# One fused two-layer network: the last routed expert's result is stored before the shared chunks, its rows are gathered at a given pace, and the order tables around it are rewritten

### What does this kernel compute?

```python
h = silu(einsum('ecd,edh->ech', xe, w1)) * einsum('ecd,edh->ech', xe, w3)      # layer 0, routed
out = einsum('ech,ehd->ecd', h, w2) * buf_w.reshape(E, cap, 1)
y = zeros((N + 1, DIM)).at[buf_tok].add(out.reshape(E * cap, DIM))[:N]
z = silu(xf @ sw1) * (xf @ sw3) @ sw2                                          # layer 0, shared
...
x = einsum('bti,bio->bto', x, W[cat_ids]) + b[cat_ids][:, None, :]             # layer 1, matrix of the item
...
h = layernorm(x, ln1_g, ln1_b)                                                 # layer 1, attention
qkv = (h @ Wqkv).reshape(Bb, Tt, H, 3 * hd)
...
probs = softmax(where(causal, einsum('bqhd,bkhd->bhqk', q, k) / sqrt(hd), -1e9))
attn = einsum('bhqk,bkhd->bqhd', probs, v).reshape(Bb, Tt, d) @ Wproj
```

### Which lines change?

The last routed part's down products come directly after its own up units, ahead of the tail (the tail has 20 steps on TensorE in place of 23). Its result is stored in three pieces, each after the copy of its own rows. Of the 24 gathers of the first three items, 21 wait for a semaphore that TensorE raises at a named step (all but the first of the first item and the last of the other two). The FIRST tables have new positions for the tail of 20 steps, and in them the first item's scores stand ahead of the second item's normalisation and projections.

```diff
@@ -808,7 +808,7 @@
                         yield "split_w", (j + 1, i)
                 if j + 1 < E0:
                     yield "load_xe", j + 1
-            if pt >= NPT - 1:
+            if pt == TAIL - 1 or pt >= NPT - 1:
                 if late:
                     yield "split_h", late
                 late = None
@@ -819,15 +819,19 @@
                 yield "turn_xe", (parts[nxt][0] - 1, 1)
             elif nxt < NPT:
                 yield "split_x", nxt
-            if pt > NSH:
+            if pt > NSH and pt != TAIL:
                 yield "down", (pt - 1, 0)
             if turning:
                 yield "turn_xe", (parts[nxt][0] - 1, 2)
-            if pt > NSH:
+            if pt > NSH and pt != TAIL:
                 for u in range(1, down_pairs(pt - 1)):
                     yield "down", (pt - 1, u)
                 if not shared(pt - 1):
                     yield "store", parts[pt - 1][0] - 1
+            if pt == TAIL - 1:
+                for u in range(down_pairs(pt)):
+                    yield "down", (pt, u)
+                yield "store", parts[pt][0] - 1
             if pt < NPT and j < SH:
                 yield "split_w", (j + 1, 2)
                 if j + 1 + NW0 <= SH:
@@ -853,6 +857,12 @@
         for step, a in experts0_order():
             if step == "load_w":
                 sp_load_w(e, a)
+            elif step == "store" and a == E0 - 1:
+                for u in range(down_pairs(NSH + a)):
+                    w = len(down_tiles(NSH + a, u))
+                    e.wait_ge(s_down_out, down_at[NSH + a, u] + 1)
+                    e.dma_start(done0[a * CAP0 + 2 * u * P:a * CAP0 + (2 * u + w) * P, :].rearrange("(s p) d -> p s d", p=P),
+                                res[:, a % 2, 2 * u:2 * u + w, :]).then_inc(s_res_out[a % 2], 16)
             elif step == "store":
                 e.wait_ge(s_down_out, down_done(NSH + a))
                 e.dma_start(done0[a * CAP0:(a + 1) * CAP0, :].rearrange("(s p) d -> p s d", p=P),
@@ -1220,23 +1230,24 @@
 
 
     PE_FIRST = (
-        (14, "x_turn", 0), (15, "matrix", 0), (17, "norm_turn", 0), (18, "qk", 0, 0), (18, "qk", 0, 1),
-        (20, "turn_qk", 0, 0), (20, "turn_qk", 0, 1), (20, "v", 0), (20, "x_turn", 1), (23, "matrix", 1),
-        (23, "tail_done", 0), (23, "norm_turn", 1), (23, "scores", 0, 0, 0), (23, "scores", 0, 0, 1), (23, "scores", 0, 0, 2),
-        (23, "qk", 1, 0), (23, "qk", 1, 1))
+        (9, "x_turn", 0), (10, "matrix", 0), (12, "norm_turn", 0), (13, "qk", 0, 0), (13, "qk", 0, 1),
+        (15, "turn_qk", 0, 0), (15, "turn_qk", 0, 1), (16, "v", 0), (17, "x_turn", 1), (18, "matrix", 1),
+        (20, "tail_done", 0), (20, "scores", 0, 0, 0), (20, "scores", 0, 0, 1), (20, "scores", 0, 0, 2),
+        (20, "norm_turn", 1), (20, "qk", 1, 0), (20, "qk", 1, 1))
     DVE_FIRST = (
-        (20, "combine", 0, 0), (22, "combine", 0, 1), (26, "matrix", 0), (26, "norm", 0, 0), (26, "scale", 0, 0),
-        (29, "casts", 0), (29, "values_begin", 0), (29, "combine", 1, 0), (31, "qk", 0, 0), (31, "qk", 0, 1),
-        (31, "combine", 1, 1), (34, "split", 0, 0), (34, "split", 0, 1), (38, "matrix", 1), (38, "norm", 1, 0),
-        (38, "scale", 1, 0), (38, "tail_done", 0), (38, "values_begin", 1), (38, "row_max", 0, 0, 0),
-        (38, "row_max", 0, 0, 1), (38, "row_max", 0, 0, 2), (38, "qk", 1, 0), (38, "qk", 1, 1))
+        (11, "combine", 0, 0), (13, "combine", 0, 1), (18, "casts", 0), (18, "matrix", 0), (18, "norm", 0, 0),
+        (18, "scale", 0, 0), (24, "qk", 0, 0), (24, "qk", 0, 1), (25, "combine", 1, 0), (25, "values_begin", 0),
+        (27, "split", 0, 0), (27, "split", 0, 1), (28, "combine", 1, 1), (32, "matrix", 1), (32, "norm", 1, 0),
+        (32, "scale", 1, 0), (34, "tail_done", 0), (34, "row_max", 0, 0, 0),
+        (34, "row_max", 0, 0, 1), (34, "row_max", 0, 0, 2), (34, "values_begin", 1), (34, "qk", 1, 0), (34, "qk", 1, 1))
     ACT_FIRST = (
-        (16, "x_turn", 0), (20, "norm_turn", 0), (25, "split", 0, 0), (25, "split", 0, 1), (25, "v", 0), (25, "x_turn", 1), (25, "tail_done", 0), (25, "norm_turn", 1), (25, "exp", 0, 0, 0),
-        (25, "exp", 0, 0, 1), (25, "exp", 0, 0, 2))
+        (14, "x_turn", 0), (18, "norm_turn", 0), (21, "split", 0, 0), (21, "split", 0, 1), (24, "v", 0), (24, "x_turn", 1),
+        (24, "tail_done", 0), (24, "exp", 0, 0, 0), (24, "exp", 0, 0, 1), (24, "exp", 0, 0, 2), (24, "norm_turn", 1))
     POOL_FIRST = (
-        *((0, "got", 0, t, k) for t in range(TB) for k in range(K0)), *((0, "got", 1, 0, k) for k in range(K0)),
-        (0, "blocks", 0), (0, "norm", 0, 0), *((0, "got", 1, 1, k) for k in range(K0)), (0, "rows", 0), (0, "qk", 0, 0), (0, "qk", 0, 1),
-        *((0, "got", 2, t, k) for t in range(TB) for k in range(K0)), (0, "norm", 1, 0), (0, "qk", 1, 0),
+        *((0, "got", 0, t, k) for t in range(TB) for k in range(K0)), (0, "blocks", 0),
+        (0, "got", 1, 0, 0), (0, "got", 1, 0, 1), (0, "norm", 0, 0), (0, "got", 1, 0, 2), (0, "got", 1, 0, 3),
+        (0, "got", 1, 1, 0), (0, "got", 1, 1, 1), (0, "got", 1, 1, 2), (0, "rows", 0), (0, "qk", 0, 0), (0, "qk", 0, 1),
+        (0, "got", 1, 1, 3), *((0, "got", 2, t, k) for t in range(TB) for k in range(K0)), (0, "norm", 1, 0), (0, "qk", 1, 0),
         (0, "qk", 1, 1), (0, "blocks", 1))
     SP_FIRST = (
         (0, "weights", 0), (0, "weights", 1), (0, "stack", 0, 0), (0, "stack", 0, 1),
@@ -1386,12 +1397,27 @@
         e.wait_ge(s_var[j], b + 1)
         e.tensor_tensor(rs[:, j, :], ve[:, j, :], nhalf[:, :], ALU.pow).then_inc(s_rs[j], 1)
 
+    def tail_unit(pt, n):
+        return units_before(pt) + n + 1
+
+    first_gots = {
+        (0, 1): (s_lin_ps, tail_unit(TAIL, 1)), (0, 2): (s_gate_ps, tail_unit(TAIL + 1, 0)),
+        (0, 3): (s_lin_ps, tail_unit(TAIL + 1, 0)), (0, 4): (s_gate_ps, tail_unit(TAIL + 1, 1)),
+        (0, 5): (s_lin_ps, tail_unit(TAIL + 1, 1)), (0, 6): (s_down, down_at[TAIL, 0] + 1),
+        (0, 7): (s_down, down_at[TAIL, 1] + 1),
+        (1, 0): (s_down, down_at[TAIL + 1, 0] + 1), (1, 1): (s_down, down_at[TAIL + 1, 1] + 1),
+        (1, 2): (s_lin_ps, tail_unit(TAIL + 3, 0)), (1, 3): (s_gate_ps, tail_unit(TAIL + 3, 1)),
+        (1, 4): (s_lin_ps, tail_unit(TAIL + 3, 1)), (1, 5): (s_xn_turned, 1), (1, 6): (s_down, down_at[TAIL + 2, 0] + 1),
+        (2, 0): (s_lin_ps, tail_unit(TAIL + 4, 1)), (2, 1): (s_v_ps, 1), (2, 2): (s_down, down_at[TAIL + 3, 0] + 1),
+        (2, 3): (s_x1_turned, 2), (2, 4): (s_xc_ps, 2), (2, 5): (s_down, down_at[TAIL + 4, 0] + 1),
+        (2, 6): (s_down, down_at[TAIL + 4, 1] + 1)}
+
     def pool_attn(e):
         e.wait_ge(s_zero, 2)
         e.wait_ge(s_ready, 2 + K1)
         e.wait_ge(s_xe_turned, 3 * E0)
         for q in range(2):
-            e.wait_ge(s_res_out[q], 16 * (E0 // 2))
+            e.wait_ge(s_res_out[q], 16 * (E0 // 2 + (2 if q == (E0 - 1) % 2 else 0)))
         for step, b, d in rounds(POOL_FIRST, POOL_ROUND, POOL_LAST):
             if step == "blocks" and b == 0:
                 e.memset(KS0[:, :, :, :].bitcast(F32), 0.0).then_inc(s_blocks, 1)
@@ -1407,6 +1433,8 @@
                     e.wait_ge(s_comb, TB * K0 * (b - NGA + 1))
                 if b >= 3:
                     e.wait_ge(s_smax, 3 * NG * (b - 3) + GOT_PACE[t * K0 + k])
+                elif (b, t * K0 + k) in first_gots:
+                    e.wait_ge(*first_gots[b, t * K0 + k])
                 e.indirect_dma_start(
                     got0[:, b % NGA, t, k, :], None, done0,
                     bass.IndirectOffsetOnAxis(ap=slot0[:, TB * b + t, k:k + 1], axis=0)).then_inc(s_got0[b % NGA * TB + t], 16)
```

### What did one profiled run look like?

One profiled execution on the slowest core, in us unless ns is written; L12 is line 12 of the kernel. 1 busy time (PEld: TensorE's weight loads), 2 busy tenths in 40 slices (PEclk: granted clock), 3 DMA queues, 4 the chain that ended last, 5 costly groups with the idle time before them and its releaser, 6 DMA issues.

```text
span 1528.6 us, 26383 instructions
## 1 busy us (share of the span) xinstructions
PE 1400.2 (92%) x9265; PEld 1191.2 (78%) x9265; DVE 1063.3 (70%) x2514; ACT 898.7 (59%) x2092; POOL 651.6 (43%) x624
## 2 busy tenths in 40 slices
PE   7987799999999997789999999999729999999997
PEld 5765799999999996558777677677618888888886
DVE  2998577777777775667887888886435666666654
ACT  5775345555555552258887887888616465465452
POOL 0222344434444313454556656654344445345333
PEclk9997999999999998899999999999759999999999
DMA  6421256666655633547667677566423343234212
GB/s 175 140 79 37 65 152 177 175 176 184 170 168 169 181 94 106 100 83 125 139 127 139 111 122 142 110 116 96 107 74 92 86 107 71 56 102 96 43 22 28
DMA packets 134323, 173.53 MB, mean 114 GB/s; under 512 B 21461, under 2 KB 106272, under 8 KB 134192
## 3 DMA queue, kind: packets, MB, share of 16 engines
q1 hardware_dynamic: 106032, 119.89, 30.9%
q0 software_dynamic: 28160, 51.96, 17.8%
HBM read 107.28 MB, written 42.08 MB: 98 GB/s over the span
## 4 chain that ended last, share of the span: by engine, by line
PE 72%; DVE 9%; issue 6%; DMA 6%; ACT 2%; POOL 2%; another core or an unknown queue 2%; SPq 1%; POOLq 0%; DVEq 0%; ACTq 0%
PE banks L929 33%; PE banks L1949 8%; PE banks L1437 5%; PE banks L1480 4%; PE banks L1951 4%; DMA xe<-pooled,idx 4%; PE banks L1533 3%; PE banks L991 2%; PE banks L451 2%; PE banks L1493 2%; PE banks L1454 2%; PE banks L1495 1%; PE banks L1925 1%; PE banks L1547 1%
## 5 line engine op out<-in xcount | busy, mean ns | idle before, releaser
L929 PE MATMUL banks<-hi_x,hi_w 128*128 128x320 f32 (+1 forms) x832 | 290.8, 349 | 18.0 <-issue 10.5
L929 PE MATMUL banks<-lo_x,hi_w 128*128 128x320 f32 (+1 forms) x832 | 288.3, 347 | 0.0
L929 PE MATMUL banks<-hi_x,lo_w 128*128 128x320 f32 (+1 forms) x832 | 288.0, 346 | 0.0
L870 POOL DMA_INDIRECT xe<-pooled,idx x160 | 159.7, 998 | 234.2 <-DVE hidden L964 104.0
L1584 ACT ACTIVATE PN<-banks,smax 128x256 f32<-128x256 f32 (+1 forms) x512 | 180.5, 442 | 12.8 <-DVE smax L1690 12.8
L929 PEld LDWEIGHTS banks<-hi_x,hi_w 128*128 128x128 f32 x832 | 159.8, 192 | 33.8 <-issue 17.7
L1949 PE MATMUL banks<-down_w,hi_h 128*128 128x512 f32 x512 | 184.4, 402 | 0.0
L1410 POOL DMA_INDIRECT got<-done,slot x128 | 125.5, 981 | 134.5 <-DVE smax L1690 70.1
L1910 POOL DMA_INDIRECT out<-X,tab x64 | 100.1, 1565 | 187.0 <-DVE X L2014 173.4
L929 PEld LDWEIGHTS banks<-hi_x,lo_w 128*128 128x128 f32 x832 | 159.7, 192 | 13.9
L929 PEld LDWEIGHTS banks<-lo_x,hi_w 128*128 128x128 f32 x832 | 160.1, 192 | 12.6 <-issue 0.2
(11 more groups left out here) (194 smaller groups left out, 3299.4 us busy)
## 6 DMA issues: line engine op xcount, KB each, us to landing
w<-in_L_ffn_w SPq DMA_DIRECT2D x96, 256.0 KB
done<-res SPq DMA_DIRECT2D x32, 640.0 KB
BIG<-in_L_ffn_W SPq DMA_DIRECT2D x16, 1024.0 KB
QS<-parts_qk SPq DMA_DIRECT2D x96, 128.0 KB
KS<-parts_qk SPq DMA_DIRECT2D x96, 128.0 KB
mask<-in_c_masks SPq DMA_DIRECT2D x16, 257.0 KB, 2.9
pooled<-XF SPq DMA_DIRECT2D x16, 256.0 KB, 3.2
WS<-in_L_cond_W SPq DMA_DIRECT2D x16, 256.0 KB
```

The costliest lines, as they stand in the source:

```text
L870: e.indirect_dma_start(xe[:, n % NXE, i, :], None, pooled, bass.IndirectOffsetOnAxis(ap=idx0[:, n * NS0 + i:n * NS0 + i + 1], axis=0)).the ...
L929: last = e.matmul(o, a[i], b[j], start=start and k == 0, stop=stop and k == 2, skip_group_check=True)
```

### How long did it take before?

| | |
|---|---|
| time, median of 3 runs | 1528.45 us (1522.48 to 1532.55) |
| span of the profiled execution | 1528.6 us |
| TensorE busy | 1400.2 us (92%) |
| VectorE busy | 1063.3 us (70%) |
| ScalarE busy | 898.7 us (59%) |
| GpSimd busy | 651.6 us (43%) |
| chain that ended last, by engine | PE 72%, DVE 9%, issue 6%, DMA 6% |
| 566.3 to 648 us, TensorE busy in these 81.7 us | 63.5 us |
| 593.4 to 606.9 us, granted TensorE clock | 0.62 |
| 690 to 900 us, TensorE busy in these 210 us | 203.6 us |

### What did the forecast say?

The prediction took a chain of latencies at the handover from layer 0 to layer 1, not TensorE's throughput, as the bound. About 6 us from an earlier start plus 6 from the stop made 12, giving 1516 us, range 1506 to 1527.

### What happened to the run time?

The kernel needs nearly the same time, 0.31% less.

| | before | after |
|---|---|---|
| time, median of 20 runs | 1529.70 us (1522.48 to 1536.45) | 1525.03 us (1520.18 to 1529.50) |
| ratio, 95% interval | | 0.9969 (0.9958 to 0.9980) |
| span of the profiled execution | 1528.6 us | 1525.8 us |
| TensorE busy | 1400.2 us | 1399.8 us |
| granted TensorE clock over the second item's eight products of q and k (650.11 to 654.20 us before, 643.63 to 649.58 after) | 0.88 | 0.61 |

The change is worth 4.7 us (0.0031 of 1529.7), where 12 were forecast. The two profiled executions reach the end of layer 0 at slightly different times, so I count from a landmark that lies ahead of everything changed: the start of VectorE's last product of the gate and linear halves of the last routed part, 562.75 us before and 564.20 us after. A number with a plus sign is a distance from the kernel's own landmark.

What follows compares the result with a forecast made beforehand.

Steps and rivals of the forecast that it cites:

- the rounds behind the first scores are only shifted: Behind the first item's scores: TensorE's 18 idle us leave room, so later rounds only shift and the gain carries through.
- The last routed product ends 5.5 us earlier: End of layer 0: one part's up units no longer precede the last routed down products, which end about 5.5 us earlier.
- The store costs 1 to 2 us less: Between last copy and first gather, 5.1 us for a 640 KB store: most stored ahead, so 1 to 2 us less.
- The pace (the waits of 21 gathers for named steps of TensorE) costs 1 us: First item's eight gathers: 1.26 us each against about 1.37 per half unit of TensorE, so about 1 us lost.
- The pace breaks the burst and removes most of the 8 us stop: After the first item's gathers: TensorE's 8.0 us stop fell into their burst; pacing removes most of it, not surely all.
- Nothing to wait for in the 8 us: After the gathers, before the first item's turn: TensorE stood still 8.0 us with nothing in the profile to wait for.
- The first item is turned 11 to 14 us earlier, and keeps its 41 us to the end of the stacking: First item's chain: turn, at 606.82 before, comes 11 to 14 us earlier; from it to the stacking transfers' end stays 41 us.
- The way to the other side, a stop with another cause that is paid twice (1537 us): At the gathers: the stop stays, gathers also wait behind TensorE, later items come late; 8 us paid again, 1537 us.

### Why was the prediction wrong: the chain came 12 us earlier, and the next item's turn gave half of it back?

**The main cause.** The change makes the first item's chain 12.5 us faster up to its first scores. It then loses 6.4 us between these scores and the turn of the second item's q and k, and another 1.8 us behind that turn. In the two profiled executions 4.3 us are left, in the medians of 20 runs 4.7. (These distances, and every time with a plus sign below, are counted from one landmark in each kernel, the start of VectorE's last product of the gate and linear halves of the last routed part.) The 6.4 us are lost by one swap in the order tables: the second item's normalisation turn now stands behind the first item's scores on TensorE and behind its exponentials on ScalarE. With that swap alone undone the kernel took 0.9937 of the time before, against 0.9969 with it. The swap alone, put into the kernel before, made it slower, 1.0043 (1.0025 to 1.0060). With the gathers' waits for TensorE taken out (these waits are the pace), the kernel took 0.9935 with the swap undone and 0.9977 with it. In these three pairs the swap costs 4.9, 6.6 and 6.4 us; the intervals of the first pair just touch (0.9916 to 0.9958 and 0.9958 to 0.9980), the other two pairs are clear of each other. With the swap undone the whole change is worth 9.6 us (6.4 to 12.9), most of the 12 that were forecast.

**How the swap costs.** TensorE's timeline of the changed kernel, from the first scores on:

```profile
636.95 0.37 PE L1480 MATMUL banks<-causal,ident_b 128*128 128x256 bf16 x1 [7.63 <-DMA KS<-parts_qk]
...
639.09 1.05 PE L451 MATMUL banks<-ident,xn 128*128 128x128 f32 x4
643.63 5.95 PE L1561 MATMUL banks<-wqkv,hT 128*128 128x512 f32 x8 [3.48 <-ACT hT L1640]
```

The second item's normalised rows had been ready since 633.3 us, but they are turned only behind the scores, at 639.1. The turned rows were there at 640.1. ScalarE takes its steps in the order of its table, so its copy of them stood behind the first item's maximum, a table load of 1.28 us and eight exponentials of 2.6 us; it began at 642.4 and ended at 643.5. q and k then start 6.7 us behind the scores' beginning, where the kernel before needed 2.1: 4.5 us. Of these, 2.3 us are the wait for ScalarE; the rest is the turn and the copy themselves, which the kernel before had done ahead of its scores. No run moved the turn on one of the two engines alone. The Trainium skill, page "ScalarE: Activation LUTs", section "What ACT_TABLE_LOAD costs", puts the load at about 1283 ns and a drain at about 1380 ns. By that the trace agrees on the load (1.28 us); a drain behind it is not to be seen, the first exponential starts 0.02 us later, and here the measurement decides.

The other 1.9 us of the 6.4 lie between the start of q and k and their turn (9.25 us against 7.40). The eight products of q and k took 5.95 us in place of 4.09, at a granted clock of 0.61 over them against 0.88. TensorE had stood for 7.6 us waiting for the stacking transfers, and from 638 to 648 us its granted clock was 0.50, the 1.2 GHz level. The Trainium skill, page "TensorE: Matmul & The Clock Gate", section "What's actually happening", says that there are just two levels, 1.2 and 2.4 GHz, and that the lower one follows idle time; the trace agrees with its 0.50 behind that wait. This part is not the swap's alone: with the swap undone q and k still took 5.12 us, at 0.70.

**The step that failed.** The forecast said that the rounds behind the first scores are only shifted, and so carried the first item's gain straight to the end. The rounds are shifted with the second item's q and k, not with the first item's scores. In seven kernels (before, changed, and five in which parts of the change were undone or taken alone) the time from that turn to the end stayed within 871.1 to 873.8 us, while the first scores moved by 13.3 us. The 6.4 us between the scores and that turn stood at nothing in the forecast's sum, though the swap was in the diff.

The other steps, point by point:

- *The last routed product ends 5.5 us earlier.* Its last copy ended 4.5 us earlier from the landmark. It now follows directly on the part before it and waits for VectorE to free a bank (0.61 us).
- *The store costs 1 to 2 us less.* 2.8 us from the last copy to the first gather in place of 5.1, so 2.2. Together the first gather came 6.7 us earlier; 6.5 to 7.5 had been forecast.
- *The pace (the waits of 21 gathers for named steps of TensorE) costs 1 us.* Mis-sized: the first and the eighth gather were 13.7 us apart in place of 8.8, 4.9 us more. Between the second and the third gather TensorE itself stopped for 2.7 us, as the split that its next product needs came from VectorE only at 581.2 us; the gathers wait behind that stop. The same stop of 2.69 us stands in all four kernels with the earlier product, with the pace and without, and in none of the other three. But the pace's cost did not reach the turn: with the waits taken out, the eighth gather came 4.6 us earlier and the first item's turn 0.8 us later.
- *The pace breaks the burst and removes most of the 8 us stop.* The stop did go, but in the changed kernel not through the pace. With the waits taken out of it the first item's gathers came in a burst again, and nothing stopped on it. With the waits put into the kernel before, TensorE's stop did shrink, from 8.0 us to two of 2.3 and 2.2, and the turn came 5.9 us earlier; but the burst stayed, and ScalarE still stood for 5.6 and 3.2 us. That kernel gained 6.6 us (0.9957), so the pace has a worth in the old order, about what the whole change has; in the new order it has none that could be measured (0.9935 without and 0.9937 with it, the swap undone in both).
- *Nothing to wait for in the 8 us.* This reading of the chain was too quick. TensorE's next product needed a split that VectorE ended at 601.3 us, and it began at 601.4. The engines whose waits the trace puts down to nothing that it names were ScalarE (6.6 us) and VectorE (8.6 us).
- *The first item is turned 11 to 14 us earlier, and keeps its 41 us to the end of the stacking.* 11.4 us earlier; to the first scores 40.3 us in place of 41.4. The size came out, by luck: the sum had 6 us up to the last gather and 6 from the stop, and measured were 1.9 up to the eighth gather and 9.6 behind it. In the changed kernel the turn does not hang on the gathers: TensorE works without a gap from 581.25 us to the turn. From the landmark to the turn it stood for 4.0 us in place of 8.5 and worked for 28.5 in place of 35.4, with 169 products in place of 193 ahead of the turn and a granted clock of 1.00 in place of 0.88.
- *The way to the other side, a stop with another cause that is paid twice (1537 us),* did not come.

What stays open: why ScalarE and VectorE stand still at these places with nothing that the profile shows, where the 1.8 us behind the second item's turn come from, and why the first item's burst no longer meets such a stop once the routed product stands earlier. No run took that apart.

### What carries over to other kernels?

When a chain of latencies is shortened, look at which later step the steady rounds hang on, and follow the gain to that step; here it was the second item's q and k, 10 us behind the first scores. A step that is ready early belongs ahead of a step that still waits, on every engine that takes the two in the order of a table: here the one that stood behind paid for the other's maximum, load and exponentials. A wait worth having in one order can be worth nothing in another, so single parts of a change are tried each by itself and also left out of the whole.

### What did the runs show of the hardware?

Two things had not been expected. The table load can carry a wait: in the changed kernel the trace shows the load released by the row maximum, and it ran only 0.1 us after it (638.59 to 638.68 us); with the second item's copy ahead of it the load shows no wait of its own and ran at once behind the copy (638.53), before the first maximum had even begun (639.01). The place of an activation next to a load thus decided whether 1.28 us were hidden. And the clock made part of a delay good: in the kernel with the second item's turn ahead and without the gathers' waits, TensorE worked on tail products until shortly before the scores, had the full clock over q and k (1.00), and did them in 3.67 us, where the kernel with the waits began them 2.9 us earlier but took 5.12 us (clock 0.70).
